# A feed forward that contracts 192 channels as 128 + 64, with the 64-row products of gate and up in two row halves of the array

### What is the reference?

```python
def _rmsnorm(x, w):
    xf = x.astype(jnp.float32)
    var = jnp.mean(xf * xf, axis=-1, keepdims=True)
    return (xf * jax.lax.rsqrt(var + EPS) * w).astype(x.dtype)
...
    h = x + ctx @ w_o.T
    g = _rmsnorm(h, w_ln2)                                                  # 1024 tokens x 192
    ffn = jax.nn.silu(g @ w_ffn_w1.T) * (g @ w_ffn_w3.T) @ w_ffn_w2.T       # 192 -> 768 -> 192
    return h + ffn
```

### What was edited?

The 192 input channels of the feed forward are contracted as 128 + 64. The weights of both products lie in one tile `w13` of 128 rows and three parts: the first 128 channels of gate, those of up, and the last 64 channels of gate (rows 0 to 63) and of up (rows 64 to 127). The last 64 channels of the turned input are evicted twice, to rows 0 to 63 and to rows 64 to 127. Blocks are taken two by two: four products of 128 rows, then four of 64 rows, gate's in the upper half of the rows and up's in the lower. Two successive batches use banks 0 to 3 and 4 to 7, and the waits follow that.

```diff
+    def gate_bank(f):
+        return banks[:, f // 2 % 2 * 4 + f % 2, :]
+    def up_bank(f):
+        return banks[:, f // 2 % 2 * 4 + 2 + f % 2, :]
...
                     if p > 0:
                         dve.wait_ge(out_done, PT * p)
-                    nc.vector.tensor_tensor(w.hT[:, f, :], w.sg[:, f % 2, :], banks[:, 2 + f % 2, :],
+                    nc.vector.tensor_tensor(w.hT[:, f, :], w.sg[:, f % 2, :], up_bank(f),
                                             ALU.mult).then_inc(h_ready, 1)
...
                     act.wait_ge(turned, 2 * p + c + 1)
-                    nc.scalar.activation(w.xTs[p][0:CH, c, :], banks[0:CH, c, :], ACT.Identity, scale=w.fnw[:, c:c + 1],
-                                         bias=0.0).then_inc(xT_ready, 1)
+                    for r in ((span(0, WIDE),), (span(0, NARROW), span(NARROW, NARROW)))[c]:
+                        ins = nc.scalar.activation(w.ffn_xTs[p][r, c, :], banks[0:(WIDE, NARROW)[c], c, :], ACT.Identity,
+                                                   scale=w.fnw[0:(WIDE, NARROW)[c], c:c + 1], bias=0.0)
+                    ins.then_inc(xT_ready, 1)
...
-                    nc.scalar.activation(w.sg[:, f % 2, :], banks[:, f % 2, :], ACT.Silu).then_inc(act_done, 1)
+                    nc.scalar.activation(w.sg[:, f % 2, :], gate_bank(f), ACT.Silu).then_inc(act_done, 1)
...
-            turn_pair(nc, banks, xn, ident, turned, 0, 0)
+            turn_pair_split(nc, banks, xn, ident, turned, 0, 0)
             pe.wait_ge(w.ffn_loaded, 16 * len(w.ffn_loads))
             fill(nc, env, 10, 7)
             for p in range(PAIRS):
                 pe.wait_ge(xT_ready, 2 * p + 2)
-                for f in range(NF):
-                    g = NF * p + f
-                    if g >= 2:
-                        pe.wait_ge(h_ready, g - 1)
-                    x = lambda k, r: w.xTs[p][0:r, k, :]
-                    dense(nc, banks[:, f % 2, :], lambda k, r: w.w1[0:r, k, f * P:(f + 1) * P], x)
-                    dense(nc, banks[:, 2 + f % 2, :], lambda k, r: w.w3[0:r, k, f * P:(f + 1) * P], x).then_inc(up_done, 1)
+                for first in range(0, NF, 2):
+                    if first == 2 and p > 0:
+                        pe.wait_ge(added, PT * p)
+                    elif first == 4 or p > 0:
+                        pe.wait_ge(h_ready, NF * p + (0, 0, 2)[first // 2])
+                    x = w.ffn_xTs[p]
+                    for f in (first, first + 1):
+                        cols = slice(f * P, (f + 1) * P)
+                        nc.tensor.matmul(gate_bank(f), w.w13[:, 0, cols], x[:, 0, :], start=True, stop=False)
+                        nc.tensor.matmul(up_bank(f), w.w13[:, 1, cols], x[:, 0, :], start=True, stop=False)
+                    for f in (first, first + 1):
+                        for half, bank in enumerate((gate_bank(f), up_bank(f))):
+                            r = span(NARROW * half, NARROW)
+                            ins = nc.tensor.matmul(bank, w.w13[r, 2, f * P:(f + 1) * P], x[r, 1, :], start=False, stop=True)
+                        ins.then_inc(up_done, 1)
                 if p == 0:
                     pe.wait_ge(act_done, NF)
                     pe.wait_ge(normed, 1)
-                    turn_pair(nc, banks, xn, ident, turned, 1, 0)
+                    turn_pair_split(nc, banks, xn, ident, turned, 1, 0)
...
                         if t == 0:
-                            pe.wait_ge(h_ready, NF * p + f + 1)
+                            pe.wait_ge(h_ready, NF * p + max(f + 1, 4))
...
-                    w.w1, w.w3 = load("w1", [CH + 1, 2, FF], "L3a_w1", True), load("w3", [CH + 1, 2, FF], "L3a_w3", True)
+                    w.w13 = load("w13", [P, 3, FF], "L3a_w13", True)
...
-                    x.route_xTs = (x.pair_xT[:, 0], x.pair_xT[:, 1])
+                    x.route_xTs = w.ffn_xTs = (x.pair_xT[:, 0], x.pair_xT[:, 1])
```

More of the change, by code:

```diff
@@ L2163 @@
          ("L0_ln2_b", CH, (2,)), ("L2f_norm1", CH, (2,)), ("L2f_norm2", CH, (2,)), ("L3a_norm1", CH, (2,)),
-         ("L3a_norm2", CH, (2,)), ("L2f_norm2s", P, (2,)),
+         ("L3a_norm2", P, (2,)), ("L2f_norm2s", P, (2,)),
          ("L2f_wr", CH, (2, 16)), ("L3f_wr", P, (2, 8)), ("L3f_rb", P, (8,)))
@@ L2630, in _lay_out @@
         [_groups(np, n) for n in (q, _swapped(q), k, _swapped(k))] + [v, i["L3_attn_w_o"].T], 1))
-    a["L3a_norm1"], a["L3a_norm2"] = _columns(i["L3_attn_w_ln1"]), _columns(i["L3_attn_w_ln2"])
-    a["L3a_w1"], a["L3a_w3"] = _chunked(np, i["L3_attn_w_ffn_w1"].T), _chunked(np, i["L3_attn_w_ffn_w3"].T)
+    norm2 = i["L3_attn_w_ln2"]
+    a["L3a_norm1"] = _columns(i["L3_attn_w_ln1"])
+    a["L3a_norm2"] = np.stack([norm2[0:WIDE], np.concatenate([norm2[WIDE:], norm2[WIDE:]])], 1)
+    w1, w3 = i["L3_attn_w_ffn_w1"].T, i["L3_attn_w_ffn_w3"].T
+    a["L3a_w13"] = np.stack([w1[0:WIDE], w3[0:WIDE], np.concatenate([w1[WIDE:], w3[WIDE:]], 0)], 1)
     a["L3a_w2"] = i["L3_attn_w_ffn_w2"].T.reshape(FF // P, P, C).transpose(1, 0, 2)
```

### Where does the old version spend its time?

The page is one execution under the profiler, slowest core; times in us unless marked ns, Lnnn a source line. Parts: engine busy times, 40 slices in busy tenths (PEclk is TensorE's granted clock), DMA queues, the critical chain, the costliest instruction groups (busy, mean ns, idle before and its releaser), DMA issues. The chain is left out here.

```text
span 1139.9 us, 26549 instructions
## 1 busy us (share of the span) xinstructions
PE 1040.6 (91%) x10154; PEld 679.8 (60%) x10154; DVE 599.7 (53%) x2032; ACT 382.6 (34%) x912; POOL 96.1 (8%) x133
## 2 busy tenths in 40 slices
PE   4999999999899899899998889997999899999993
PEld 2678577857656665665566764444656655855441
DVE  6461426341533631886586617774748832444774
ACT  3124321422241233871385113331128721211320
POOL 2001000000000000000000332221000000050221
PEclk9999999999999999999999999998999999999997
DMA  9110001000100000006000821112500020122113
GB/s 228 32 59 22 1 2 54 26 1 1 58 2 2 2 2 1 2 2 250 1 2 2 311 76 54 50 50 73 187 1 2 2 94 1 63 70 50 49 52 101
DMA packets 36818, 57.92 MB, mean 51 GB/s; under 512 B 14245, under 2 KB 32710, under 8 KB 35562
## 3 DMA queue, kind: packets, MB, share of 16 engines
q1 hardware_dynamic: 27402, 47.90, 13.1%
q0 software_dynamic: 3648, 8.54, 2.2%
q10 hardware_dynamic: 5664, 0.02, 0.3%
HBM read 41.24 MB, written 15.11 MB: 49 GB/s over the span
## 5 line engine op out<-in xcount | busy, mean ns | idle before, releaser
L204 PE MATMUL banks<-mask,ident 128*128 128x256 bf16 x1298 | 163.6, 278 | 18.1 <-PEq L97 10.3
L204 PEld LDWEIGHTS banks<-mask,ident 128*128 128x128 bf16 x1298 | 126.2, 100 | 43.0 <-issue 24.2
L1338 ACT ACTIVATE work<-work,nmax 128x128 f32<-128x128 f32 (+1 forms) x288 | 107.3, 444 | 28.6 <-DVE nmax L1377 27.1
L2124 DVE COPY up<-W 128x1152 f32 x88 | 62.9, 757 | 75.1 <-issue 53.0
L1377 DVE CUSTOM_DVE_ANT_0 work<-banks,causal 128x128 f32<-128x128 f32 (+1 forms) x288 | 85.7, 354 | 29.3 <-PE banks L1262 28.8
L719 ACT ACTIVATE work<-banks 98x1024 f32<-98x1024 f32 (+1 forms) x48 | 49.2, 1024 | 116.7 <-PE banks L565 116.7
L233 PE MATMUL banks<-xT,weights 96*128 96x512 f32 (+3 forms) x160 | 76.9, 620 | 4.3 <-ACT xT L626 2.6
L824 DVE TENSOR_REDUCE nmax<-banks 98x4 f32<-98x784 f32 (+1 forms) x48 | 52.6, 1099 | 46.7 <-PE banks L518 46.5
L565 PE MATMUL banks<-Q,K 64*98 64x196 f32 (+2 forms) x960 | 71.9, 288 | 4.6 <-ACT work L719 4.5
L565 PEld LDWEIGHTS banks<-Q,K 64*98 64x98 f32 (+1 forms) x960 | 60.4, 167 | 18.3 <-issue 17.1
L2038 PE MATMUL banks<-up,sxT 128*64 128x384 f32 x352 | 66.4, 498 | 1.6 <-DVE up L2124 0.3
(11 more groups left out here) (279 smaller groups left out, 1592.8 us busy)
## 6 DMA issues: line engine op xcount, KB each, us to landing
W<-in_L2f_w SPq DMA_DIRECT2D x1, 6912.0 KB, 19.6
slots<-zeros SPq DMA_DIRECT2D x11, 512.0 KB, 3.6
xin<-slots SPq DMA_DIRECT2D x44, 128.0 KB, 2.1
W<-in_L2f_w SPq DMA_DIRECT2D x1, 5184.0 KB, 16.2
W<-in_L3f_w SPq DMA_DIRECT2D x1, 3456.0 KB, 16.2
W<-in_L3f_w SPq DMA_DIRECT2D x1, 2592.0 KB, 9.5
weights<-in_L_weights SPq DMA_DIRECT2D x2, 1008.0 KB
W<-in_L2f_w SPq DMA_DIRECT2D x1, 1728.0 KB, 7.0
```

The lines of the kernel that those rows point to most:

```text
L204: nc.tensor.matmul(env.banks[:, bank, first:first + 2 * P], env.ident16[:, :], env.mask16[:, :, :], start=True, stop=True)
L1338: ins = nc.scalar.activation(w.Pr[:, u % 4, j, 0:width(t)], w.Pr[:, u % 4, j, 0:width(t)], ACT.Exp, bias=w.nmax[:, u % 4, j:j + 1], scale= ...
L2124: ins = nc.vector.tensor_copy(w.up[:, par, j, :], w.W[:, bass.ds(e, 1), 0:UP_PART].rearrange("p o f -> p (o f)"))
```

### How fast was the old version?

| what | value |
|---|---|
| median of three runs | 1144.68 us (1144.21 to 1150.74) |
| profiled execution, its own time | 1141.65 us |
| span of the profile | 1139.9 us |
| granted clock, mean over the span | 0.985 of full |
| PE busy | 1040.6 us (91%) |
| DVE busy | 599.7 us (53%) |
| ACT busy | 382.6 us (34%) |
| feed forward of L3a | about 919 to 982 us of the span |

### Faster or slower?

The edit saved 0.6% of the run time.

| | before | changed |
|---|---|---|
| median of five runs of each | 1144.21 us (1143.85 to 1150.74) | 1137.87 us (1136.88 to 1140.32) |
| ratio | | 0.994, 95% interval 0.9915 to 0.9966 |
| span of the profiled execution | 1139.9 us | 1136.4 us |
| PE busy (TensorE's products) | 1040.6 us | 1035.0 us |
| feed forward of L3a, start to start of the next stage | 64.05 us | 56.60 us |

The kernel is 6.3 us (0.6%) faster. The stage was timed by two transfers of weights: SyncE issues one as the stage begins and one as the next begins. The rows are of the kernel before and then of the changed one (timeline, SyncE's queue; start us, us, engine, line).

What follows compares the result with a forecast made beforehand. TensorE was taken to set the pace in the third layer's feed forward, with stages following each other behind barriers. 10.3 - 2.2 - 0.6 = 7.5 us, from 1144.7 to 1137.2 us, range 1132.5 to 1142.0.

Steps and rivals of the forecast that it cites:

- the halves: Third layer's feed forward: 64-row products of gate and up run side by side, saving 5.16 us a pair, 10.3 us in all.
- changes of rows: Third layer's feed forward, TensorE: each change between full and half rows costs about 0.2 us, 2.2 us for eleven.
- The third eviction: Turned input, ScalarE: three evictions, not two; about 0.63 us paid in the first pair, hidden behind down products in the second.
- No new waits: Two alternating sets of four banks: Silu and product (1.3 us) end long before a set returns (5.5 us), costing nothing.
- The feared case: Gate and up halves, in two-block batches, run one after another: 10.3 us lost, change and eviction costs stay, 1147.5 us.

### Why was the prediction right, term by term?

The forecast was 1137.2 us, a gain of 7.5 us, as 10.3 us for the halves, less 2.2 us for changes of rows and 0.6 us for an eviction. The kernel took 1137.87 us against 1144.21 for the kernel before, a gain of 6.3 us (ratio 0.994, interval 0.9915 to 0.9966, so 3.9 to 9.7 us). The stage with the change became 7.45 us shorter, from 64.05 to 56.60 us. That the time itself came within 0.7 us of the forecast is partly luck: the gain was 1.1 us less, but the median of the kernel before was also 0.5 us under the 1144.7 us that the forecast began from.

**The main cause: gate's and up's 64-row products run at the same time, in the two halves of the array.** With all of them put on rows 0 to 63, and all else in the stage kept, the stage took 66.85 us in place of 56.60, and the gain was gone (ratio to the kernel before 1.0018, interval 0.9994 to 1.0042). The kernel contracts 192 channels as 128 + 64 in place of 96 + 96. The prediction took a gain of 5.16 us for each pair of images from the rows of the shared expert, which ran this pattern already: 10.3 us in all. Measured by taking it away: 10.25 us. The reason is that here a record's time goes by its columns and not by its rows (a product is two records). A record of 512 columns cost 0.43 us with 96 rows (96 of them covered 41.6 us), with 128 rows (two took 0.86 us), and with 64 rows when all used one half (weight loads 0.43 us apart); one of 192 columns and 128 rows cost 0.17 us (48 took 8.07 us). With the old split, 96 + 96, the 512 columns passed twice for each block's gate and twice for its up. With the new one they pass once with 128 rows, and once more with 64 rows for gate and up together: 1.5 passes each in place of 2. The Trainium skill, "TensorE: Matmul & The Clock Gate", "Part 3: Packing small matmuls — row/col tiling", says that a contraction of fewer than 128 rows leaves most of the array idle, and that several such products, placed in different tiles of the array, run concurrently in it. This trace agrees: eight records of 64 rows took 1.99 us in two halves and 3.70 us in one.

**Changes between 128 and 64 rows: 2.2 us forecast, confirmed in size.** The forecast was 0.2 us for each of eleven changes between products of 128 and of 64 rows. With the second of three batches begun by its 64-row products, four changes fell away and the stage was 0.79 us shorter, 0.20 us each. The weight load behind a change shows where the time may go: it begins 0.76 us after the load before it ended, where a load without a change begins after 0.24, so it is no longer hidden behind the product before it. Such a load takes 0.19 us, about the price of a change; that it is the cause is read from the trace and not tested. The Trainium skill, "TensorEngine Tiling (Array Packing)", "Key Properties", states that changing the tiling mode drains TensorE. The late load fits that, and the price here was 0.20 us a change.

**The third eviction: 0.63 us forecast, 0.69 measured.** The last 64 channels of the turned input are evicted twice, and the first pair of images has to wait for the second copy. From the start of the stage to the first gate product it was 2.71 us before (919.05 to 921.76) and 3.40 us after (921.45 to 924.85); TensorE's wait for ScalarE there grew from 0.52 to 1.19 us, by the 0.67 us that one eviction of 64 rows took. The nearest row of the kernel before, an eviction of 96 rows at 0.673 us, would have given this size. In the second pair the extra eviction ran behind the down products, as forecast: from the turning (transposing) of its input to the first product of that pair it was 8.72 us before (943.31 to 952.03) and 8.74 after (942.26 to 951.00).

**No new waits: held.** The forecast let the two alternating sets of banks and the new waits cost nothing. The rows that bound the products of the two pairs, of the kernel before and then of the changed one:

```profile
943.31 1.08 PE L212 MATMUL banks<-small,xn 128*96 128x128 f32 x8 [0.69 <-ACT sg L1650]
952.03 20.76 PE L233 MATMUL banks<-W,w 96*128 96x512 f32 x48
972.63 8.02 PE L1676 MATMUL banks<-w,work 128*128 128x192 f32 x48
```

```profile
942.26 1.09 PE L222 MATMUL banks<-small,xn 128*128 128x128 f32 x8 [0.70 <-ACT sg L1660]
951.00 1.02 PE L1677 MATMUL banks<-route_xT,w 128*128 128x512 f32 x2
967.54 8.07 PE L1694 MATMUL banks<-w,work 128*128 128x192 f32 x48
```

From the first product to what follows the pair, the first pair went from 21.55 to 17.41 us (-4.14; forecast -4.16) and the second from 20.60 to 16.54 (-4.06; forecast -3.96). With 0.69 us for the eviction and 0.06 us spread over the rest these add up to the 7.45 us. The batches and the second set of banks by themselves, with the old 96 + 96 products, left the stage at 64.04 us and the kernel at a ratio of 0.9998 (interval 0.9979 to 1.0017). VectorE and ScalarE had been idle for 31.8 and 42.6 us around these products before, so they kept up with the faster TensorE, with 24.2 and 33.6 us of idle time left.

**The feared case** was that products in batches of only two blocks would run one after another. The trace of the change shows pairs of loads every 0.43 us within each batch of four such products, so a batch of two blocks is enough. Its price was forecast well: with all 64-row products in one half the stage was 2.80 us longer than in the kernel before, where the prediction had added 2.8 us.

The 1.1 us between the stage's gain and the gain of the medians is within the interval and has no cause in the change that the runs show. The kernel's other stages vary: the profiled span became only 3.5 us shorter, since the changed kernel's profile had spent 2.40 us more before the stage (921.45 against 919.05) and 1.55 us more behind it (158.35 against 156.80). In part this is the granted clock: the changed kernel's profile has two stretches at the lower level where the other's ran at full clock, and the first of them took 5.17 us for the products that took 4.00 us in the other.

### What carries over to other kernels?

Count TensorE's work in columns, not in multiplications: a contraction of 192 split 96 + 96 fills two passes, and 128 + 64 fills one and a half, but only if two products of 64 rows stand side by side in different halves of the rows (here each wrote its own bank; two halves on one bank were not tried). The price is a second copy of the 64-row operand on the other half (0.69 us where TensorE waited for it, nothing where it did not) and 0.2 us for each change between full and half rows; take products of the same kind together, and let one batch end with the kind that the next begins with. Where a pattern of the same form runs in another stage of the kernel, its rows give the price of the change closely: here every term that was measured came within 0.1 us.

### What did the runs show of the hardware?

Outside the changed stage the changed kernel's profile took 3.95 us more than the other (7.45 less 3.5 us), and part of this is the granted clock. The changed kernel's first 5.2 us behind the start of the attention ran at a mean clock of 0.67 of full, and its first 4 us of the shared expert at 0.57, against 1.00 for both in the kernel before (stretches with busy time by engine, then granted clock, DMA share and GB/s; first two of the changed kernel, then two of the kernel before).

```profile
850.83:856.00 5.17, 5.14 (x39) 3.72 (x40) 2.00 (x17) 3.29 (x8) 0.00 (x0) 0.67 0.01 2
995.12:999.12 4.00, 3.55 (x35) 2.49 (x36) 3.10 (x17) 1.49 (x2) 0.00 (x0) 0.57 0.02 4
```

```profile
849.46:853.46 4.00, 3.90 (x39) 2.79 (x40) 1.87 (x17) 3.15 (x8) 0.00 (x0) 1.00 0.01 2
1000.49:1004.49 4.00, 3.55 (x38) 2.20 (x39) 3.09 (x17) 1.49 (x2) 0.00 (x0) 1.00 0.01 4
```

A mean of 0.57 is mostly the lower of the two levels, 1.2 and not 2.4 GHz. In the kernel before, the lower level came in the router's stage instead, while TensorE ran products that nothing waits for (L204, the fill; mean 0.90 there, against 1.00 in the changed kernel), and cost little. In the changed kernel it fell after TensorE had idled 2.4 us at the end of that stage, and lay on the shared expert's products; from there to the end this kernel took 141.3 us (995.1 to 1136.4), the other 139.4 (1000.5 to 1139.9). The first stretch begins before any changed instruction of TensorE, and of the five profiles only this one has it, although another of them (the kernel with fewer changes of rows) has the same instructions up to there. So it doesn't come with the change. Whether the second is one is left open: five profiles, in which the place and the length of the lower level differ each time, can't tell.
